# Attention with two banks for pair 0, key spreads on ScalarE, adds of x on GpSimd, and five pairs' sums copied out by ScalarE and multiplied by GpSimd

**Profile.** The page is one execution under the profiler, slowest core; times in us unless marked ns, Lnnn a source line. Parts: engine busy times, 40 slices in busy tenths (PEclk is TensorE's granted clock), DMA queues, the critical chain, the costliest instruction groups (busy, mean ns, idle before and its releaser), DMA issues. The chain is left out here.

```text
span 162.2 us, 4299 instructions; the slowest of 8 cores (160.9 to 162.2 us)
## 1 busy us (share of the span) xinstructions
PE 140.6 (87%) x1808; PEld 91.3 (56%) x1808; DVE 121.0 (75%) x246; ACT 71.9 (44%) x151; POOL 27.7 (17%) x33
## 2 busy tenths in 40 slices
PE   6989779689887988999998999999987999999530
PEld 6965467476766874633675667667783332334420
DVE  6799985999997597582886364553678999969563
ACT  3157784545661046422493645333019663550001
POOL 1097463255700000410000000000000000035000
PEclk9999978999999999999999999999999999999995
DMA  4996000000000000000000000000000004250001
GB/s 118 211 273 176 0 0 6 0 4 0 4 6 0 4 0 0 4 4 0 0 0 4 2 0 4 0 4 0 0 0 16 25 3 54 41 35 0 0 0 65
DMA packets 3857, 4.31 MB, mean 27 GB/s; under 512 B 1152, under 2 KB 3008, under 8 KB 3840
## 3 DMA queue, kind: packets, MB, share of 16 engines
q1 hardware_dynamic: 3840, 4.05, 11.5%
HBM read 3.13 MB, written 0.26 MB: 21 GB/s over the span
## 5 line engine op out<-in xcount | busy, mean ns | idle before, releaser
L937 PE MATMUL pair<-xs,w1s 96*32 96x256 f32 (+1 forms) x216 | 15.9, 451 | 0.3 <-DVE xs L826 0.3
L1095 ACT ACTIVATE z<-pair,bias 128x138 f32<-128x138 f32 x32 | 9.4, 378 | 13.3 <-PE pair L1134 13.3
L1051 DVE COPY g<-pair 74x512 f32<-74x512 f32 x8 | 5.5, 687 | 11.9 <-PE pair L1154 11.9
L1258 POOL TENSOR_TENSOR sums<-sums,lifted 128x512 f32<-128x512 f32 x1 | 1.3, 1280 | 74.6 <-DVE lifted L1339 74.6
L397 POOL TENSOR_TENSOR X<-X,mx 128x1024 f32<-128x1024 f32 x6 | 11.4, 1903 | 14.4 <-DVE mx L457 14.4
L937 PEld LDWEIGHTS pair<-xs,w1s 96*32 96x32 f32 x216 | 6.9, 110 | 9.2 <-issue 5.4
L574 ACT ACTIVATE PT<-T 128x512 f32<-128x512 f32 x16 | 8.8, 594 | 7.4 <-PE T L655 7.4
L655 PE MATMUL T<-ident,X 128*128 128x128 f32 x64 | 9.0, 280 | 3.5 <-ACT X L564 3.5
L1153 PE MATMUL pair<-dm,z 128*74 128x64 f32 x128 | 11.3, 235 | 0.0
L191 PE MATMUL pair<-ident 128*128 128x128 f32 x86 | 11.2, 281 | 0.0
L564 ACT ACTIVATE X<-X 128x1024 f32<-128x1024 f32 (+1 forms) x10 | 8.9, 888 | 5.3 <-POOL X L397 3.7
(11 more groups left out here) (205 smaller groups left out, 301.6 us busy)
## 6 DMA issues: line engine op xcount, KB each, us to landing
xw<-in_xw SPq DMA_DIRECT2D x2, 256.0 KB, 3.8
x<-in_x SPq DMA_DIRECT2D x1, 512.0 KB, 7.2
masks<-in_masks SPq DMA_DIRECT2D x1, 384.0 KB, 6.5
spread_y<-head_tanh SPq DMA_DIRECT2D x1, 256.0 KB
own_mask<-head_sig SPq DMA_DIRECT2D x8, 32.0 KB, 3.7
out<-y SPq DMA_DIRECT2D x2, 128.0 KB, 1.8
w3p<-in_w3p SPq DMA_DIRECT2D x1, 192.0 KB
w3m<-in_w3m SPq DMA_DIRECT2D x1, 192.0 KB
```

Of the source, the lines that this page charges most:

```text
L937: last = nc.tensor.matmul(acc[half][g][C * b:C * b + C, columns], wts[:, 3 * g + row, :], xs[:, b, rows.start + row:rows.stop + row, :].re ...
L1095: nc.scalar.activation(dst, src, ACT.Prelu, bias=bias, alpha=SLOPE).then_inc(s["z_ready"], 1)
```

**Timings so far.**

| | us |
|---|---|
| median of 3 runs (lowest to highest) | 164.73 (164.48 to 165.1) |
| the profiled execution | 164.63 |
| its span on the slowest core | 162.2 |
| busy: PE, PEld | 140.6, 91.3 |
| busy: DVE, ACT, POOL | 121.0, 71.9, 27.7 |

**Task.**

```python
x = jnp.roll(x, (-SHIFT, -SHIFT), axis=(2, 3))
qkv = jnp.einsum('bchw,oc->bohw', x, qkv_w)
# 64 windows of 8 x 8 tokens, 4 heads of 8 channels
attn = jnp.einsum('wnqd,wnkd->wnqk', q, k) * SCALE
attn = attn + bias[None]
attn = attn.reshape(B, nW, NH, N, N) + mask[None, :, None]
attn = jax.nn.softmax(attn, axis=-1).reshape(B * nW, NH, N, N)
out = jnp.einsum('wnqk,wnkd->wnqd', attn, v)
out = jnp.einsum('bchw,oc->bohw', out, proj_w) + proj_b[None, :, None, None]
out = jnp.roll(out, (SHIFT, SHIFT), axis=(2, 3))
```

**Patch.** Pair 0's two windows get a score bank each, with a signal each. The head spreads of the keys move: those of pair 1 from VectorE and of pairs 2 and 3 from GpSimd to ScalarE, which spreads straight from the bank; three of the four spreads of the second row of windows move from ScalarE to GpSimd. GpSimd subtracts the maxima of pairs 0 and 7 too. For pairs 0 to 4 ScalarE copies the sums from O into a buffer `raw`, VectorE takes the reciprocal there, and GpSimd multiplies. ScalarE copies the second row's values out (four copies that VectorE made). ScalarE copies two blocks of the output projection out, and GpSimd adds them to x, one ahead of and one behind `prepare`, which makes constants for the next layer. Pairs 6 and 7 put their sums into S[1] banks, in part. TensorE's order changes at pairs 0, 1 and 7. The core of the diff:

```diff
-        inv = mem.sb("inv", [P, 2, TOK])
+        inv = [mem.sb(f"inv{i}", [P, 2, TOK]) for i in range(2)]
         On = mem.sb("On", [P, NW, 2, TOK])
+        raw = [mem.sb(f"raw{i}", [P, 2, P + TOK]) for i in range(2)]
...
-        OUT_BANKS = [[V[:, :]] * 2, [S[0][:, 0, :], S[0][:, 1, :], S[1][:, 0, :]]]
+        OUT_BANKS = [[V[:, :]] * 2, [S[0][:, 0, :], S[0][:, 1, :], V[:, :]]]
+        OUT_COPIES = {(0, 0): R[0][:, :, :].rearrange("p w q -> p (w q)"), (1, 0): R[1][:, :, :].rearrange("p w q -> p (w q)")}
+        BY_POOL = range(0, 5)
...
+        def sums_bank(j, w):
+
+            return S[1][:, 0, :] if j == LAST - 1 else S[1][:, 1, :] if (j, w) == (LAST, 1) else O[:, :]
+
+        def normalised(eng, pairs):
+
+            after(eng, s["normed_pool"], min(pairs, len(BY_POOL)))
+            after(eng, s["normed"], pairs - len(BY_POOL))
...
+        def scores_of(j, w):
+
+            return by_window(S[w] if j == 0 else S[(j + 1) % 2], w)
+
+        def scored_through(j, w):
+
+            return 1 + w if j == 0 else j + 2
...
+            def subtract(j, w):
+                pool.wait_ge(s["mx_ready"], pieces_through(j, w))
+                nc.gpsimd.tensor_tensor(groups(X[j % DEEP], w), groups(X[j % DEEP], w), spread_out(mx[j % DEEP], w), ALU.subtract)\
+                    .then_inc(s["d_pool"], 1)
...
+            def multiply(j):
+                first = 2 * (j % (NW // 2))
+                pool.wait_ge(s["inv_ready"], j + 1)
+                if j >= NW // 2:
+                    pool.wait_ge(s["proj_done"], 1)
+                inverse = inv[(j + 1) % 2][:, :, :].rearrange("p w (b q) -> p w b q", b=1).broadcast_to([P, 2, 2, TOK])
+                nc.gpsimd.tensor_tensor(On[:, first:first + 2, :, :], raw[j % 2][:, :, 0:P].rearrange("p w (b q) -> p w b q", b=2), inverse, ALU.mult)\
+                    .then_inc(s["normed_pool"], 1)
+
+            for i in range(NVARIANT - 2):
+                shifted_table(i)
             pool.wait_ge(s["masks_set"], 2)
-            pool.wait_ge(s["k_copied"], 1)
-            for h in range(NH):
-                spread(FRONT[2], h)
-            pool.wait_ge(s["table_ready"], NVARIANT - 1)
-            for j in range(1, LAST):
-                pool.wait_ge(s["mx_ready"], pieces_through(j, 1))
-                nc.gpsimd.tensor_tensor(groups(X[j % DEEP]), groups(X[j % DEEP]), spread_out(mx[j % DEEP]), ALU.subtract).then_inc(s["d_pool"], 1)
-                if j + 1 in SHARED:
-                    add_shared(j + 1)
+            for j in range(LAST):
+                for w in pieces_of(j):
+                    subtract(j, w)
+                if j < 3:
+                    spread_keys(j)
+                if j - 3 in BY_POOL:
+                    multiply(j - 3)
+                if j == 3:
+                    shifted_table(NVARIANT - 2)
+            subtract(LAST, 0)
+            multiply(BY_POOL[-1])
+            subtract(LAST, 1)
+
+            def add_rows(r, i, copied):
+                pool.wait_ge(s["out_copied"], copied)
+                for half in range(r + 1):
+                    for dst, src in residual_pieces(r, half, i):
+                        nc.gpsimd.tensor_tensor(dst, src, dst, ALU.add).then_inc(s["x_pool"], 1)
+
+            pool.wait_ge(x_loaded, 16)
+            add_rows(0, 0, 1)
             prepare(nc, pool, keep)
+            add_rows(1, 0, 2)
...
-            for i, windows in enumerate(FRONT[0:2]):
-                dve.wait_ge(s["k_done"], i + 1)
-                for h in range(NH):
-                    dst, keys, only = keys_for(bank_windows(KEY_BANKS[i], windows), 0, windows, h)
-                    nc.vector.tensor_scalar(dst, keys, only, None, ALU.mult).then_inc(s["k_spread"], 1)
+            dve.wait_ge(s["k_done"], 1)
+            for h in range(NH):
+                dst, keys, only = keys_for(bank_windows(KEY_BANKS[0], FRONT[0]), 0, FRONT[0], h)
+                nc.vector.tensor_scalar(dst, keys, only, None, ALU.mult).then_inc(s["k_spread"], 1)
...
-                    if j == 0:
-                        subtract(j, w)
-                if j == 1:
+                if j == 2:
                     dve.wait_ge(s["q_done"], len(FRONT) + 1)
                     nc.vector.tensor_scalar(LQ[1][:, :, :], bank_windows(V, range(NW)), SCALE, None, ALU.mult).then_inc(s["q_row"], 1)
                 if j >= 3:
                     divide(j - 3, None, j - 2)
...
-                if j == 3:
-                    dve.wait_ge(s["v_done"], 2)
-                    dve.wait_ge(s["v_zero"], 2)
-                    for odd, i in VALUE_PIECES:
-                        nc.vector.tensor_copy(*value_piece(1, odd, i)).then_inc(s["v_dve"], 1)
             for w in range(2):
                 add_bias(LAST, w)
                 maximum(LAST, w)
-                subtract(LAST, w)
                 divide(LAST - 3 + w, None, LAST - 2 + w)
-            dve.wait_ge(x_loaded, 16)
-            dve.wait_ge(s["proj_done"], 2)
-            add_rows(0, 0)
-            statistics(0, SHIFT, WS, NADD)
             divide(LAST - 1, None, LAST)
-            dve.wait_ge(s["proj_done"], 3)
-            add_rows(1, 0)
+            statistics(0, SHIFT, WS, 3, 0)
             for w in range(2):
                 divide(LAST, w, LAST + 1 + w)
+            dve.wait_ge(x_loaded, 16)
             for i in range(1, 3):
                 dve.wait_ge(s["proj_done"], 3 + i)
                 add_rows(1, i)
-            statistics(1, RQ - SHIFT, SHIFT, NADD + 2 + 2 + 2)
-            statistics(2, 0, SHIFT, NADD + 2 + 2 + 4)
+            statistics(1, RQ - SHIFT, SHIFT, 4, 2 + 2)
+            statistics(2, 0, SHIFT, 5, 2 + 4)
...
+            def spread_front(i):
+                act.wait_ge(s["k_done"], i + 1)
+                act.wait_ge(s["masks_set"], 2)
+                for h in range(NH):
+                    dst, keys, only = keys_for(bank_windows(KEY_BANKS[i], FRONT[i]), 0, FRONT[i], h)
+                    nc.scalar.activation(dst, keys, ACT.Identity, scale=only).then_inc(s["k_act"], 1)
...
+            def copy_sums(j):
+                act.wait_ge(s["pv_done"], 2 * j + 2)
+                after(act, s["normed_pool"], j - 1)
+                nc.scalar.activation(raw[j % 2][:, :, :], O[:, :].rearrange("p (w c) -> p w c", w=2)[:, :, 0:P + TOK], ACT.Copy).then_inc(s["o_copied"], 1)
...
             copy_queries(1, FRONT[1])
-            copy_keys(0, FRONT[2], KEY_BANKS[2], len(FRONT))
+            for i in range(1, 3):
+                spread_front(i)
             copy_queries(2, FRONT[2])
-            act.wait_ge(s["v_zero"], 1)
-            act.wait_ge(s["v_done"], 1)
-            for odd, i in VALUE_PIECES:
-                nc.scalar.activation(*value_piece(0, odd, i), ACT.Copy).then_inc(s["v_act"], 1)
-            for j in range(NPAIR):
-                if j + 2 in SHARED and j > 0:
-                    copy_scores(j + 2)
-                for w in pieces_of(j):
-                    exps(j, w)
-                if j == 0:
-                    copy_keys(1, range(NW), V, len(FRONT) + 1)
-                    if 2 in SHARED:
-                        copy_scores(2)
+            exps(0, 0)
+            copy_keys()
+            exps(0, 1)
+            for w in range(2):
+                copy_t(0, w)
+            spread_keys(3)
+            for j in range(1, LAST):
+                exps(j, None)
+                if j - 2 in BY_POOL:
+                    copy_sums(j - 2)
+                if j == 1:
+                    copy_values(0)
+                if j == 3:
+                    copy_values(1)
                 for w in range(2):
                     copy_t(j, w)
-                if j == 0:
-                    spread_keys(0)
-                    spread_keys(1)
-                if j == 1:
-                    spread_keys(2)
-                    spread_keys(3)
+            exps(LAST, 0)
+            copy_t(LAST, 0)
+            act.wait_ge(s["proj_done"], 2)
+            nc.scalar.activation(OUT_COPIES[0, 0], V[:, :], ACT.Copy).then_inc(s["out_copied"], 1)
+            exps(LAST, 1)
+            copy_t(LAST, 1)
+            act.wait_ge(s["proj_done"], 3)
+            nc.scalar.activation(*(a.rearrange("p (h c) -> p h c", h=2)[:, :, 0:SHIFT * WS * 4] for a in (OUT_COPIES[1, 0], OUT_BANKS[1][0])), ACT.Copy)\
+                .then_inc(s["out_copied"], 1)
...
-            pe.wait_ge(s["v_loaded"], 16)
-            pe.wait_ge(s["k_spread"], 2 * NH)
-            project_v(0)
             scores(1)
             pe.wait_ge(s["r_pool"], 1)
             project(1, range(NW), wk, V, s["k_done"])
 
-            for j in range(NPAIR):
+            for j in range(LAST):
                 if j + 2 < NPAIR:
                     scores(j + 2)
-                if j == 0:
-                    pe.wait_ge(s["k_copied"], 1)
-                    pe.wait_ge(s["q_copied"], len(FRONT))
                 for w in range(2):
                     transposes(j, w)
                 if j == 0:
-                    pe.wait_ge(s["k_copied"], 2)
```

(144 more changed lines are left out.)

**Estimate beforehand.** The prediction took VectorE to set the attention's pace (busy 3.93 of 4.00 us): 8.0 us of work removed and about 1 us less wait, up to 9 us, less 1.5, gave 7.5 us gained: 157.2 us, range 154.8 to 160.6.

**Effect.** Run time went down by 4.3%.

The changed kernel takes 157.88 us (median of 4 runs) where the kernel before, run beside it, takes 164.91 us: ratio 0.9566, with a 95% interval of 0.9522 to 0.961. One of the four runs took 176.73 us, in a slower state of the chip in which cores of one die show a lower granted clock (0.82); ratios leave such runs out, and the other three have a median of 157.79 us. The span of the slowest core went from 162.2 to 156.3 us in a profiled execution of 157.97 us.

The account below looks back on a forecast made before the run.

Parts of the forecast that it names:

- Four subtractions and a spread off VectorE, 3.3 us: Attention: four subtractions leaving VectorE gain 2.8 us, and pair 1's spread, 1.11 us long, counts for about 0.5.
- Five multiplications, 1.7 us, and a period of 3.35 us: Attention: five multiplications leaving VectorE gain 1.7 us; the period per pair falls from 3.7 to about 3.35 us.
- Value copies, 1.8 us: Attention: the value copies leaving VectorE gain 1.8 us.
- Adds of x, 1.2 us: Adds of x leaving VectorE gain 0.8 and about 0.4 us.
- VectorE's wait for pair 0's sums shrinks by 1 us: Attention: VectorE's 2.27 us wait for the first sums shrinks by about 1 us, since pair 1 comes earlier.
- 1.5 us taken off for new waits: Attention and its end: 1.5 us deducted for waits on GpSimd and ScalarE and for the end's chain through GpSimd's subtraction.
- The clock: Attention, middle of the pairs: granted clock read as full; no gain from the clock in the sum.
- The rival way, GpSimd as the pace at over 4.2 us a pair: Attention: GpSimd with its added work sets the pace, kernel about 166 us; chance of any slower result 0.06.
- the prediction had 3.1: Attention, pairs 1 to 3: GpSimd sets the pace at 3.1 us a pair, then stays under 3.35.

**Why the prediction was right in its result and wrong in its sum.**

The prediction said 157.2 us (154.8 to 160.6) from a sum of VectorE's removed work; 157.88 us was measured. The direction and the cause in the main hold: the attention got shorter because work left VectorE. But terms that were too large were balanced by one that was not there, so that the sum came within 0.7 us of the result is luck in part.

The main cause of the measured outcome is work that left VectorE in the attention, with the clock's fall that went along with it: on two cores whose first layer norm comes at the same time (6.97 us) the next layer's norm starts 6.67 us earlier (55.89 to 49.22). By stage, 1.95 us of this are won by the start of pair 3, where pair 0's subtractions, a spread and a shared score bank went off VectorE's path, 1.65 us between pairs 3 and 4, where the value copies (1.8 us) and a multiplication (0.3 us) went while the wait for the first sums grew from 0.67 to 1.27 us, 0.3 us from pair 4 to 7, 1.2 us behind it, and 1.6 us because TensorE's clock no longer falls after a wait of 2.07 us at 19 us. Pair 0's subtractions, the multiplications, the value copies and the adds of x were each put back alone, and the clock's fall was taken away alone in the kernel before. The score banks of pair 0, the spreads, pair 7's subtractions and the new order at the end were not, and their shares are argued from the stages only.

- *Four subtractions and a spread off VectorE, 3.3 us.* Right where tested: with the two subtractions of pair 0 put back the kernel took 160.04 us, 2.2 us more, of which 1.5 us show on a core whose clock stays up, a little more than their busy time of 1.4 us; the rest came with a fall of TensorE's clock on two cores. Pair 7's two and the spread were not tried alone.
- *Five multiplications, 1.7 us, and a period of 3.35 us.* This is the step that failed. With them back on VectorE, and ScalarE's copies of the sums gone, the kernel took 157.92 us, the same. GpSimd's product needs ScalarE's copy of the sums out of the bank, and the reciprocal waits for that copy: 1.27 us the first time, of which 0.7 us passes while ScalarE still works on an exponential ahead of the copy (the sums are done at 21.69 us, the copy starts at 22.48). From pair 5 to 7 two multiplications of 0.34 us each were replaced by waits of 0.52 and 0.16 us for such copies, the same 0.68 us; and pair 5 starts at 27.3 us with or without them, when TensorE's scores are there. The period from pair 4 to 7 became 3.6 us ((34.73 - 23.88) / 3) against 3.7. The Trainium skill ("GPSIMD Engine Reference", "Key points") says that GpSimd cannot access PSUM, the memory in which the banks lie; no run here tried it. What the runs show is the price of the way round: 0.49 us of ScalarE for each pair, and the waits above.
- *Value copies, 1.8 us.* Too large: with them back on VectorE, one pair later than before, the kernel took 158.70 us, 0.8 us more; VectorE's later waits took up the rest.
- *Adds of x, 1.2 us.* Too large as work: put back on VectorE, they cost 0.3 us on a core whose clock stays up. The kernel as a whole took 159.44 us, 1.6 us more, since on four of eight cores TensorE's clock fell ahead of the next norm, and 14 dummy products there took 2.93 us instead of 1.81.
- *VectorE's wait for pair 0's sums shrinks by 1 us.* It went from 2.27 to 1.27 us, but for another reason: without the clock's fall it was only 0.67 us in the kernel before (the fall made the other 1.6), so the changed kernel added 0.6 us of wait. That the number came out is luck.
- *1.5 us taken off for new waits.* The waits were looked for in the right places (ScalarE, the end), but undersized: between the two norms VectorE worked 8.5 us less and, without the clock's part, 5.1 us (6.67 - 1.6) were gained, so 3.4 us went back into waits.
- *The clock was left out, a term put at nothing.* In the profile before, the row of slices showed a 7 in the clock's line, and two cores had a span of 160.9 us instead of 162.2; the prediction took only the stretch from 33 to 37 us, where the clock is full. With TensorE kept busy in its two long waits by fitted dummy products, and nothing else changed, the kernel before took 163.79 us, about 1.1 us less (ratio 0.9931), and the cores that had fallen became 1.6 us faster at the next norm.

The rival way, GpSimd as the pace at over 4.2 us a pair, did not come. GpSimd was busy without a gap from 15.03 to 23.7 us, at 2.9 us a pair where the prediction had 3.1, and had idle time from then on.

**What to carry to other kernels.**

Removed busy time counts only where its engine had no wait next to it, and a part that another engine can take over only from a copy brings that copy, and the queue of the engine that makes it, into the chain: here five multiplications, copied out and moved, bought nothing. In a kernel timed by its slowest core look at the granted clock of every core, not of one core or the mean: six cores at 0.977 to 0.981 beside two at 0.987 and 0.988 were 1.3 us of span. Fill a TensorE wait with dummies that end before the wait does, and look at the next wait too. With dummies that ran 1.1 us too long the next norm came 1.05 us later even on a core with the full clock, and on four cores the clock fell behind the next wait; together this gave the whole gain back.

**What the runs showed of the hardware.**

- A wait of 2.07 us of TensorE (19.2 to 21.3 us) was followed by a fall of the granted clock on six of eight cores in one execution; by the mean clocks of the cores, one to six of eight fell in the others. With the adds of x back on VectorE two to four cores fell in each of four executions, not the same ones each time, and the kernel's time was steady all the same (159.30 to 159.52 us), since the slowest core always was one of them. The fallen level reads 0.50, that is 1.2 of 2.4 GHz. The Trainium skill ("TensorE: Matmul & The Clock Gate", "Part 1: The HAM clock gate") states that the gate has only two levels, half and full rate; the trace agrees: on core 0 before the change every half microsecond from 21.5 to 24.5 us reads 0.50 and from 25.0 on 1.00, and readings as 0.62 or 0.53 are means of longer stretches that hold both.
- A filled gap can move the fall: with the first wait filled, four cores fell behind the second, at 33 to 37 us, where all cores of the kernel before had the full clock. With both waits filled no core fell.
- Dummy products meant to keep the clock up are on the critical path when it falls: 14 of them went from 1.81 to 2.93 us and the norm waited behind them.
